# A four-layer mixer kernel: the quantized layer without its clips to the integer range

## The edit

Every clip to the integer range is left out: two of 128x2048 for the weights, two of 128x512 for each chunk of the activations, one of 128x512 for each hidden block. The instruction that took MAGIC away from a clipped tile now takes it from the rounded tile itself, and waits for the rounding. The order of what is left is the same, except that a hidden block is no longer clipped one block ahead.

```diff
-            act.wait_ge(sem.w1_clip, 1)
+            act.wait_ge(sem.win_m, 1)
             nc.scalar.activation(m.stq[:], m.st[:], ACT.Identity, bias=m.nmagic[:]).then_inc(sem.win_q, 1)
...
-            act.wait_ge(sem.w1_clip, 2)
+            act.wait_ge(sem.wout_m, 1)
             nc.scalar.activation(m.w_out[:], m.st2[:], ACT.Identity, bias=m.nmagic[:]).then_inc(sem.wout_q, 1)
...
-            def clip(done, t):
-                dve.wait_ge(done, 1)
-                nc.vector.tensor_scalar(t[:], t[:], MAGIC + 127.0, MAGIC - 128.0, ALU.min, ALU.max).then_inc(sem.w1_clip, 1)
...
             body(1, 1)
-            clip(sem.win_m, m.st)
             body(2, 2)
-            clip(sem.wout_m, m.st2)
...
                     nc.vector.tensor_scalar(m.qt[:, c % 2, h], m.du[:, c, h], s1[:, SX], MAGIC, ALU.mult, ALU.add).then_inc(sem.q_dve, 1)
                 for h in range(KD):
-                    i = 2 * c + h
                     t = m.qt[:, c % 2, h]
-                    dve.wait_ge(sem.q_dve, 4 * c + h + 1)
-                    nc.vector.tensor_scalar(t, t, MAGIC + 32767.0, MAGIC - 32768.0, ALU.min, ALU.max).then_inc(sem.q_dve, 1)
-                for h in range(KD):
-                    i = 2 * c + h
-                    t = m.qt[:, c % 2, h]
-                    dve.wait_ge(sem.q_dve, 4 * c + h + 3)
+                    dve.wait_ge(sem.q_dve, 2 * c + h + 1)
                     nc.vector.tensor_scalar(t, t, MAGIC, None, ALU.subtract).then_inc(sem.q_int, 1)
...
-            def clip(c, k):
+            def scaled(c, k):
                 t = c * KF1 + k
                 if k % 2:
                     dve.wait_ge(sem.g_round_odd, c * (KF1 // 2) + k // 2 + 1)
                 else:
                     dve.wait_ge(sem.g_round, c * (KF1 // 2) + k // 2 + 1)
-                nc.vector.tensor_scalar(m.hid[:, t], m.hid[:, t], MAGIC + 32767.0, MAGIC - 32768.0, ALU.min, ALU.max)\
-                  .then_inc(sem.g_clip, 1)
+                nc.vector.tensor_scalar(m.hid[:, t], m.hid[:, t], MAGIC, s1[:, WOUT_A][:, k:k + 1], ALU.subtract, ALU.mult)\
+                  .then_inc(sem.g_scaled, 1)
...
                         odd(c + (k + 2) // KF1, (k + 2) % KF1)
-                    if rep < NC - 1 or k < KF1 - 1:
-                        clip(c + (k + 1) // KF1, (k + 1) % KF1)
-                    dve.wait_ge(sem.g_clip, t + 1)
-                    nc.vector.tensor_scalar(m.hid[:, t], m.hid[:, t], MAGIC, s1[:, WOUT_A][:, k:k + 1], ALU.subtract, ALU.mult)\
-                      .then_inc(sem.g_scaled, 1)
+                    scaled(c, k)
                     if k - 1 in DVE_LOWS:
                         low(dve, t - 1, k - 1, rep >= 1 or k - 1 >= GS, sem.g_low)
             odd(0, 1)
-            clip(0, 0)
             segments(dve, [0, 1, NC - 1, NC], body)
```

More of the change, by code:

```diff
@@ L2057 @@
 h1_act h1_mm g_act sums g_mm h2_act h2_mm h3_act h3_mm th_act th_mm coupl_b cs_done t_done y_upd x1_part x1_sum""".split()
-L1_SEMS = """raw_loaded du_c_pool w1_loaded l1_const lap du_a lap_mm win_q win_t win_m win_mm du_u us_edge du_d du_c w1_scale wout_m w1_clip
+L1_SEMS = """raw_loaded du_c_pool w1_loaded l1_const lap du_a lap_mm win_q win_t win_m win_mm du_u us_edge du_d du_c w1_scale wout_m
 wout_q w1_dve w1_rec us_mid du_b du_done du_max q_done hid_act hid_mm q_int q_high q_dve hid_max g_round g_mm1
-x2_sum o1_act g_scaled g_high g_low g_low_pool g_round_odd g_clip""".split()
+x2_sum o1_act g_scaled g_high g_low g_low_pool g_round_odd""".split()
 L2_SEMS = """tok2_mm xs_copied tok2_act y2_added turn2_mm y2_low h2a_act h2a_mm w2_low w2_low_pool x3_sum h2a_low o2_mm
```

## The program it belongs to

```python
def quantize_w8_per(w, axis):
    amax = jnp.clip(jnp.max(jnp.abs(w), axis=axis, keepdims=True), 1e-08, None)
    scale = 127.0 / amax
    w_q = jnp.clip(jnp.round(w * scale), -128.0, 127.0) / scale
    return _ste(w, w_q)

def quantize_a16(x):
    amax = jnp.clip(jnp.max(jnp.abs(x)), 1e-08, None)
    scale = 32767.0 / amax
    x_q = jnp.clip(jnp.round(x * scale), -32768.0, 32767.0) / scale
    return _ste(x, x_q)

W_in_sim = quantize_w8_per(W_in, axis=0)      # 256 x 1024
W_out_sim = quantize_w8_per(W_out, axis=1)    # 1024 x 256
x_sim = quantize_a16(x)                       # x: a Laplacian-like term of the tokens
hidden = jax.nn.gelu(x_sim @ W_in_sim + b_in, approximate=False)
hidden_sim = quantize_a16(hidden)
out = hidden_sim @ W_out_sim + b_out
```

## Baseline

| what | value |
|---|---|
| time, median of 3 runs (lowest to highest) | 1512.3 us (1510.94 to 1514.03) |
| profiled execution: its time; its span | 1514.93 us; 1513.2 us |
| busy share of the span: PE, DVE, ACT, POOL | 83%, 59%, 46%, 30% |
| third stage: first start to last start of DVE L1019 | 414.2 to 540.2 us |
| DVE L1007 (clip of a hidden block), two forms | x48, mean 687 ns, 33.0 us; x16, mean 552 ns, 8.7 us |
| POOL L976 (low part), L985 (adding to X) | x40, mean 1486 ns; x14, mean 1474 ns |
| PE L1040, high and low part | x128, 68.1 us; x128, 61.6 us |

### Its profile

How to read it: one execution, slowest core, us unless ns; L and a number is a source line. 1 busy time by engine, 2 the same in 40 slices (tenths; PEclk the granted TensorE clock), 3 DMA queues, 4 the chain that set the end, 5 groups by cost and what they waited for, 6 DMA issues and landing times. The chain is left out here.

```text
span 1513.2 us, 23654 instructions
## 1 busy us (share of the span) xinstructions
PE 1252.0 (83%) x6163; PEld 925.3 (61%) x6172; DVE 895.3 (59%) x1656; ACT 697.1 (46%) x1331; POOL 449.8 (30%) x406
## 2 busy tenths in 40 slices
PE   4689994547776737999997999999997589999995
PEld 3433331213344425887885888888886478888885
DVE  2424456997999945344334666665665376555553
ACT  2234443747855523353343555444553354444442
POOL 2200001673256644000002133333223243434443
PEclk9999997788987767999998999999997699999998
DMA  5000001000010004313204001111139734444443
GB/s 188 0 1 0 0 0 56 0 0 0 0 56 1 0 22 159 98 55 98 69 0 77 1 29 43 42 42 42 38 115 287 258 57 71 69 70 67 70 72 44
DMA packets 79590, 87.00 MB, mean 57 GB/s; under 512 B 15436, under 2 KB 72228, under 8 KB 79268
## 3 DMA queue, kind: packets, MB, share of 16 engines
q1 hardware_dynamic: 56898, 54.17, 12.2%
q0 software_dynamic: 16608, 27.08, 9.1%
q10 hardware_dynamic: 6018, 4.97, 1.1%
HBM read 54.87 MB, written 31.33 MB: 57 GB/s over the span
## 5 line engine op out<-in xcount | busy, mean ns | idle before, releaser
L1907 POOL DMA_INDIRECT out<-eo,zr x78 | 123.0, 1577 | 188.3 <-DVE eo L2049 173.6
L74 PE MATMUL ex_o<-ewHL,exH 128*128 x624 | 122.7, 294 | 6.9 <-DVE exL L2040 5.6
L1991 ACT ACTIVATE ehF<-ex_h 128x512 f32<-128x512 f32 x78 | 46.6, 598 | 159.9 <-DVE ex_h L2033 159.9
L74 PE MATMUL ex_h<-ewHL,zxH 128*128 x312 | 105.9, 421 | 7.7 <-ACT ehF L1991 3.7
L2040 DVE TENSOR_TENSOR exL<-ex_x,exH 128x512 fp32r<-128x512 f32 x78 | 54.0, 692 | 88.5 <-ACT exH L1997 88.5
L1040 PE MATMUL l_o<-gH,w_out 128*128 128x512 f32 x128 | 68.1, 532 | 43.4 <-POOL gL L976 28.2
L74 PEld LDWEIGHTS ex_o<-ewHL,exH 128*128 128x128 f32 x624 | 96.9, 191 | 10.3 <-issue 10.2
L1151 ACT ACTIVATE h2H__5181<-l_h,biases 128x512 fp32r<-128x512 f32 x64 | 44.1, 689 | 113.1 <-PE l_h L74 108.9
L1830 POOL CAST w2H<-we 128x512 fp32r x64 | 41.0, 662 | 181.9 <-PE l_e L74 175.2
L416 PE MATMUL l_h<-Y,cnw 128*128 128x512 f32 x192 | 89.4, 609 | 4.1 <-PEq L303 4.1
L74 PE MATMUL ex_o<-ewHL,exL 128*128 x312 | 88.6, 284 | 0.0
(11 more groups left out here) (326 smaller groups left out, 3583.5 us busy)
## 6 DMA issues: line engine op xcount, KB each, us to landing
cw<-in_c_w SPq DMA_DIRECT2D x64, 256.0 KB, 2.9
zr<-z_rows SPq DMA_DIRECT2D x78, 129.0 KB, 2.0
z_rows<-pad SPq DMA_DIRECT2D x32, 258.0 KB, 5.6
ew<-in_ew POOLq DMA_DIRECT2D x12, 512.0 KB, 8.9
X<-in_xT SPq DMA_DIRECT2D x8, 512.0 KB, 11.2
out<-xt ACTq DMA_DIRECT2D x8, 512.0 KB, 3.4
cw<-in_c_wT SPq DMA_DIRECT2D x8, 256.0 KB, 7.0
raw_w<-in_f_w SPq DMA_DIRECT2D x2, 1024.0 KB, 6.2
```

Source lines behind the costliest of these rows:

```text
L74: last = nc.tensor.matmul(out, weights[a], data[b], start=start and n == 0, stop=stop and n == len(PARTS) - 1)
L1907: pool.indirect_dma_start(out, bass.IndirectOffsetOnAxis(ap=m.zr[:, t % RING, TOKEN:TOKEN + 1].bitcast(I32), axis=0), m.eo[:, t % RING], N ...
L1991: nc.scalar.activation(m.ehF[:, rep % 2], ps_h[:, rep % 2], ACT.Gelu).then_inc(sem.eh_act, 1)
```

## Expected

The prediction took VectorE to bound the third stage, taking turns with GpSimd; 14 us there, 1.5 in the second stage and 2.5 in the first sum to 18 us, giving 1494 us, range 1486 to 1503 us.

## Measured

New time over old: 0.9849, so faster.

| | before | after |
|---|---|---|
| median (lowest to highest), 4 runs each | 1512.55 us (1510.94 to 1514.03) | 1489.81 us (1488.26 to 1490.77) |
| ratio of the runs, 95% interval | | 0.9849 (0.9832 to 0.9866) |
| profiled execution: time; span | 1514.93; 1513.2 us | 1489.76; 1488.0 us |
| first gelu, second stage | 349.7 us | 347.8 us |
| last gelu, second stage | 408.1 us | 403.8 us |

The change takes 22.7 us off the median. The two profiled executions differ by 25.2 us of span, because that of the kernel before was 2.4 us above its median. Of the 25.2 us, 4.3 us are gained before the third stage begins (412.7 - 408.4) and 19.9 us in it; the rest of the span, from the last of these matmuls to the end, is 967.5 us before and 966.5 us after.

The account below looks back on a forecast made before the run.

Parts of the forecast that it names:

- What a clip is worth: Third stage: a clip holds VectorE for 0.34 us, not its mean duration; eight per chunk give 2.7 us, 22 us in all.
- One stretched VectorE instruction for each of GpSimd's: Third stage: each GpSimd instruction stretches one of VectorE's; 7 of about 1.45 us and 16 free of 0.38 make 16.2 us per chunk.
- What the waits take off the gain: Third stage: VectorE's low parts wait for ScalarE's copy, GpSimd and TensorE near their limits; 14 us of the 22 remain.
- the clock: Third stage: TensorE's granted clock of only 0.84, one reason given for taking 14 us of the 22.
- The stages ahead: First stage: two clips of 1.4 us each, 2.5 us taken; second: 5.4 us on VectorE, 1.5 come out, 0.7 at its start.
- The term for the third stage: Third stage, bound by VectorE: 14 us gained of the 22 us that its clips hold VectorE.

## Afterwards

### Why the prediction was right in direction and close in size

**The main cause.** The third stage of the quantized layer, second product and quantization of the hidden blocks, is set by VectorE, in its own instructions and in its turns with GpSimd, and the removed clips were VectorE time there. By the profiled executions the stage went from 133.0 to 113.1 us: 19.9 us, where the median time of the kernel fell by 22.7. The number that shows the cause: with every clip gone but the same instruction run in its place on a tile that nobody reads, the stage took 132.6 us. With the hidden blocks' clips alone left out the kernel took 1493.0 us, 19.4 less than the 1512.45 us of before.

**What a clip is worth: right.** The prediction priced a clip at the 0.34 us by which it delays the next instruction, 22 us for 64, and not at its mean duration, by which it would have been 41.7 us. The stage gave 19.9 us, and from the first to the last start of VectorE's instructions it gave 21.4 us (412.69 to 541.64 before, 408.41 to 515.98 after). The stretched clips (14 of the 64 took over 1.05 us) did not give back their stretch, because what stretches them is GpSimd, whose instructions stayed: in the kernel after, another VectorE instruction or a wait stands against GpSimd's.

**One stretched VectorE instruction for each of GpSimd's: right.** It was read from one spot of the timeline, where the prediction called the instruction of 1.50 us a clip. That row is the rounding of an odd block; the clip right behind it took 1.51 us, so the price was not touched by the slip:

```profile
462.50 1.51 DVE L1007 TENSOR_SCALAR hid<-hid  x1
```

Counted over the stage before, VectorE has 53 such instructions against GpSimd's 54. With 14 of GpSimd's made short, 39 are left and the stage is 15.7 us shorter. That fits the Trainium skill, "SBUF — State Buffer", section "Who interferes with whom": VectorE in a 2-port mode, in which it also uses the pair of ports that it shares with GpSimd, and GpSimd exclude each other for a whole instruction, and the second to start blocks. This case agrees for `tensor_scalar`: 0.47 us free, 1.5 us against GpSimd.

**What the waits take off the gain: wrong in size.** This is the step that missed. The prediction took 8 of the 22 us off, because VectorE's low parts would wait for ScalarE's copy and GpSimd and TensorE would come near their limits. The waits did come, 15 of them, 13.6 us, but only 2.1 us of the 22 were lost. A wait of VectorE that lies inside a GpSimd instruction costs little, since without it VectorE would have met that instruction and been held by it: all 15 waits lie inside GpSimd's instructions, and stretched instructions fell from 53 to 39 as the waits appeared. Moving VectorE's low parts one block later took 9.1 us of the waits away and made the stage 0.5 us shorter, while the same 120 instructions grew by 7.0 us. GpSimd, TensorE and ScalarE were not near a limit: 76.4, 75.4 and 68.1 us busy of 113.1.

Of the 2.1 us lost, most is not the waits either. VectorE's own stretch had shrunk by 21.4 us, to 107.6. What comes behind it, up to the last matmul, took 4.1 us before and 5.5 us after, of that 1.75 us for VectorE's last low part, which met GpSimd, where it took 0.68 us before. The granted clock in these 5.5 us was 0.69. In the run with the clips of the hidden blocks alone left out VectorE's stretch was as long as after and its last low part as well, and the end took 3.9 us at a clock of 1.00. So the clock, which the prediction counted among the reasons for its 8 us, is worth 1.6 us at the end of the stage; that rests on one profiled execution of each. With the addition to X short as well, the stage went on down to 97.3 us.

**The stages ahead: right in sum.** Forecast 2.5 us in the first stage and 1.5 us around the second, 4.0 together; the third stage began 4.3 us sooner. The split was off. The first gelu came 1.9 us sooner, where 2.5 and 0.7 had been put, and the second stage, from first to last gelu, was 2.4 us shorter (58.4 to 56.0 us) where 0.8 had been put. Why the second stage gave more than was put was not tested; of the 40 us looked at, VectorE was busy 39.98 before and 38.10 after, TensorE 38.94 and 40.00. With the clips of weights and activations alone left out, the second stage was 56.1 us long and the kernel took 1509.5 us, 3.0 less than before.

**Sum.** Forecast 14 + 1.5 + 2.5 = 18 us, measured 22.7 by the medians. The term for the third stage was 14 and came out as 19.9. By the profiled executions the terms are 19.9 + 4.3 us, and 1.0 us in the layers behind, 25.2 in all; that is 2.5 more than the medians, as the profiled execution of the kernel before took 1514.93 us against its median of 1512.55.

### What to carry to other kernels

Price an instruction on a full engine by the distance to the next start where nothing disturbs it, not by its mean duration: the mean here held another engine's time (652 ns by the rows; in effect 21.4 us for 64, or 0.33 us each), which does not go away with the instruction. Where VectorE and GpSimd take turns, count GpSimd's instructions first, because each cost this stage about 1.1 us; idle time of VectorE that lay inside one of them was hardly a further cost, and taking 9.1 us of it away gained 0.5 us. To tell the engine's time from the length of a chain, put the removed instruction back on data that nobody reads.

### What the runs showed that was not expected

VectorE's `tensor_tensor` is touched too. In the kernel before, 23 of its 24 low parts met no GpSimd instruction and took 677 to 682 ns; the one that lay inside GpSimd's took 1776 ns. With the low parts one block later their median was 980 ns and the longest 1781 ns. GpSimd's own low parts had a median of 1510 ns before, 1338 ns after and 1451 ns here, so their length does not follow VectorE's low parts alone. The rows of the kernel with the low parts later:

```profile
L967 POOL TENSOR_TENSOR gL<-hid,gH x40: 1276/1451/1727, 410.6 to 516.1; 128x512 fp32r<-128x512 f32 x40
...
L967 DVE TENSOR_TENSOR gL<-hid,gH x24: 676/980/1781, 412.4 to 513.3; 128x512 fp32r<-128x512 f32 x24
```

These low parts read two tiles in SBUF. By the same page and section of the Trainium skill, "SBUF — State Buffer", "Who interferes with whom", a VectorE instruction with two SBUF inputs contends with a GpSimd instruction that reads SBUF; the 1776 ns inside a GpSimd instruction against 677 to 682 ns outside agree with that.

The mean granted clock went up, not down, as the third stage got shorter: from 0.80 to 0.89, and to 0.95 in the changed kernel with the short addition to X. It is not what shortened the stage: with VectorE's low parts one block later it was 0.82, and the stage was 112.6 us long against 113.1 at 0.89. Only at the very end, where VectorE has started its last instruction and the last 12 matmuls are left, did the clock show in the time, by the 1.6 us told above.
